# A constant 512-column bf16 matmul on TensorE in front of each aggregation of the first graph pass

**Profile.** The page is one execution under the profiler, slowest core; times in us unless marked ns, Lnnn a source line. Parts: engine busy times, 40 slices in busy tenths (PEclk is TensorE's granted clock), DMA queues, the critical chain, the costliest instruction groups (busy, mean ns, idle before and its releaser), DMA issues. The chain is left out here.

```text
span 5030.6 us, 69620 instructions
## 1 busy us (share of the span) xinstructions
PE 3815.6 (76%) x16281; PEld 2776.1 (55%) x16282; DVE 3056.2 (61%) x7623; ACT 1860.0 (37%) x5073; POOL 2456.8 (49%) x2442
## 2 busy tenths in 40 slices
PE   6977777777777669957955666666664359999998
PEld 3555555555555458847733444444443347777776
DVE  3289989888989756661065777777777761111111
ACT  1434444444444213311224555555553303333332
POOL 2176666666666430001167777777772403333332
PEclk8989999999999889977986777777786579999999
DMA  2566655555655232211184444444442441111111
GB/s 72 181 188 169 170 163 167 162 165 166 168 167 167 67 109 88 90 48 43 45 269 106 109 109 109 109 108 109 109 105 80 129 140 31 31 31 31 31 31 27
DMA packets 316127, 553.65 MB, mean 110 GB/s; under 512 B 63430, under 2 KB 213782, under 8 KB 315856
## 3 DMA queue, kind: packets, MB, share of 16 engines
q0 software_dynamic: 137120, 388.63, 29.3%
q1 hardware_dynamic: 178736, 161.98, 10.5%
HBM read 459.75 MB, written 90.62 MB: 109 GB/s over the span
## 5 line engine op out<-in xcount | busy, mean ns | idle before, releaser
L427 POOL DMA_INDIRECT attend_ring<-kv_rows,all_step_src x880 | 856.7, 974 | 453.7 <-PE attend_ps_agg L468 226.5
L942 POOL DMA_INDIRECT edge_ring<-head_rows,all_step_src x880 | 875.0, 994 | 286.3 <-issue 177.3
L978 PE MATMUL edge_ps_agg<-edge_msg,edge_sel 128*128 128x264 f32 x1760 | 664.9, 496 | 298.6 <-DVE graph_acc L1283 175.6
L468 PE MATMUL attend_ps_agg<-attend_msg,attend_sel 128*128 128x264 f32 x1760 | 575.2, 427 | 179.5 <-DVE graph_qa L785 141.1
L978 PEld LDWEIGHTS edge_ps_agg<-edge_msg,edge_sel 128*128 128x128 f32 x1760 | 382.8, 239 | 425.9 <-DVE edge_msg L1271 216.2
L2813 DVE TENSOR_TENSOR moe_gl<-moe_ps_h,moe_act 128x341 f32<-128x341 f32 x210 | 107.8, 513 | 776.4 <-PE moe_ps_h L2731 776.4
L452 PE MATMUL attend_ps_q<-graph_qa,attend_sel_t 128*128 x1760 | 514.6, 421 | 5.6 <-DVE attend_prod L680 5.3
L2731 PE MATMUL moe_ps_h<-experts_w,moe_xt 128*128 x1680 | 501.4, 451 | 0.6 <-ACT moe_xt L2762 0.6
L468 PEld LDWEIGHTS attend_ps_agg<-attend_msg,attend_sel 128*128 128x128 f32 x1760 | 315.0, 199 | 337.4 <-DVE graph_qa L785 190.4
L785 DVE SCALAR_TENSOR_TENSOR graph_qa<-graph_qa,all_step_same,attend_ps_agg 128x264 f32 x880 | 421.9, 479 | 67.4 <-PE attend_ps_agg L468 35.1
L2685 POOL DMA_INDIRECT out<-moe_y,moe_to_row x105 | 166.6, 1587 | 579.9 <-ACT moe_y L2771 568.0
(11 more groups left out here) (424 smaller groups left out, 6415.8 us busy)
## 6 DMA issues: line engine op xcount, KB each, us to landing
attend_ring<-kv_rows,all_step_src POOLq DMA_INDIRECT x880
edge_ring<-head_rows,all_step_src POOLq DMA_INDIRECT x880
kv_rows<-qkv_kv SPq DMA_DIRECT2D x25, 512.0 KB, 2.9
experts_w<-in_w_t SPq DMA_DIRECT2D x16, 682.0 KB
attend_mask<-run_starts SPq DMA_DIRECT2D x440, 8.1 KB
edge_mask<-run_starts SPq DMA_DIRECT2D x440, 8.1 KB
head_rows<-hds_hh SPq DMA_DIRECT2D x25, 264.0 KB, 6.1
qkv_x<-in_x SPq DMA_DIRECT2D x25, 256.0 KB, 3.3
```

The costliest lines, as they stand in the source:

```text
L427: nc.gpsimd.indirect_dma_start(ring[:, step % RING1, :], None, g.kv_rows, bass.IndirectOffsetOnAxis(g.step_src[:, step:step + 1], 0)).then ...
L468: nc.tensor.matmul(ps_agg[i % SUM_BANKS][:, 0:AGG], sel[:, q % 2, u % QU, :], msg[:, q % 2, u % QU, :], start=True, stop=True).then_inc(s_ ...
L942: nc.gpsimd.indirect_dma_start(ring[:, n % slots, u, :], None, g.head_rows, bass.IndirectOffsetOnAxis(g.step_src[:, step:step + 1], 0)).th ...
L978: nc.tensor.matmul(ps_agg[i % BANKS][:, 0:AGG], sel[:, q % 2, u % QU, :], msg[:, q % 2, u % QU, :], start=True, stop=True).then_inc(s_agg, 1)
```

**Old kernel.**

- time, median of 3 (lowest to highest): 5034.13 us (5032.38 to 5036.28)
- profiled execution: time, span: 5032.7 us, 5030.6 us
- from 1100 to 1300 us, busy of 200 us: TensorE, VectorE, ScalarE, GpSimd: 155.14, 178.45, 85.84, 135.44 us
- mean granted TensorE clock from 1100 to 1300 us: 0.91 of full speed
- TensorE's waits for VectorE's add (L785) before L468, 400 to 1600 us: 120.9 us in 138 waits
- VectorE's waits from 400 to 1600 us, all for PE: 32.2 us (L481 row transposes), 27.3 us (aggregations), 17.3 us (L486 carries)

**Computes.**

```python
Q, K, V = ((h @ W).reshape(n, H, HD) for W in (Wq, Wk, Wv))
score = jnp.einsum('ehd,ehd->eh', K[src], Q[dst]) / np.sqrt(HD) + edge_bias
m = jax.ops.segment_max(score, dst, num_segments=n)
ex = jnp.exp(score - m[dst])
denom = jax.ops.segment_sum(ex, dst, num_segments=n)
attn = ex / denom[dst]
out = jax.ops.segment_sum(attn[:, :, None] * V[src], dst, num_segments=n)
```

**Modification.** Ahead of each aggregation TensorE multiplies a constant bf16 tile of zeros, 128x512, by a constant 128x128 bf16 matrix, and writes the result into the bank that the aggregation then overwrites. For this the wait on the bank (`s_add`) moves ahead of the waits on the one-hot tile, the denominators and the messages. One memset and one more count of a start-up semaphore are added before the pass.

```diff
+        busy = m.sb("busy", [P, 512], BF16)
...
-            sp.wait_ge(s_made, 2)
+            sp.wait_ge(s_made, 3)
...
             def add_up(b, *steps):
                 for u in steps:
                     q, i = u // QU, b * CH + u
+                    if i >= SUM_BANKS:
+                        pe.wait_ge(s_add, i - SUM_BANKS + 1)
+                    nc.tensor.matmul(ps_agg[i % SUM_BANKS][:], g.lane_feat[:], busy[:], start=True, stop=True)
                     if u % QU == 0:
                         pe.wait_ge(s_rs, b * quarters + q + 1)
                         pe.wait_ge(s_den, b * quarters + q + 1)
...
                         pe.wait_ge(s_msg, b * PAIRS_DVE + u // 2 + 1)
-                    if i >= SUM_BANKS:
-                        pe.wait_ge(s_add, i - SUM_BANKS + 1)
                     nc.tensor.matmul(ps_agg[i % SUM_BANKS][:, 0:AGG], sel[:, q % 2, u % QU, :], msg[:, q % 2, u % QU, :],
                                      start=True, stop=True).then_inc(s_agg, 1)
...
             nc.vector.memset(keep[:], NEG).then_inc(s_made, 1)
-            v.wait_ge(s_made, 2)
+            nc.vector.memset(busy[:], 0.0).then_inc(s_made, 1)
+            v.wait_ge(s_made, 3)
```

More of the change, by code:

```diff
@@ L500, in _ @@
             pe.wait_ge(s_set, SET_OPS)
-            pe.wait_ge(s_made, 2)
+            pe.wait_ge(s_made, 3)
             place_t(0, 0)
```

**Outcome.** Change in run time: +1.1%.

The changed kernel took 5091.83 us (median of 7, 5083.22 to 5107.94) against 5035.21 us (median of 8) before: the ratio is 1.0114, 95% interval 1.0099 to 1.0129. It is 57 us slower, above the range.

The account below looks back on a forecast made before the run. The prediction took VectorE to bound the first graph's pass. It summed 5034 us + 52 us for the added matmuls - 46 us from fewer slow clock phases = 5040 us, range 4998 to 5085.

Parts of the forecast that it names:

- VectorE bounds the pass: First graph's pass, where the change acts: VectorE was taken as the bound, busy 178 of 200 us, TensorE 155.
- a 512-column matmul costs TensorE 0.22 us: Each of 880 added matmuls at the full clock; 194 us of TensorE time, 3.5 us a turn, much of it in waits.
- the added work costs 0.9 to 1.0 us a turn: Over the 55 turns of the first graph's pass: some 52 us more in all, if the clock stays as it is.
- 0.7 us at the last add: End of a turn: matmuls ahead of steps 14 and 15, and some earlier lag, put off VectorE's last add by 0.7 us.
- 0.2 us at the row transposes: Row transposes, behind the aggregations of steps 0 and 1, were to come 0.2 us later each turn.
- about 70% of the slow clock stretches go and give back 46 us: First graph's pass: added work makes TensorE busier around its longest idle stretches, so most 1.2 GHz phases go, saving 46 us.
- a pass wholly at 2.4 GHz would save 1.2 us a turn: First graph's pass: 0.84 us from mean to better turn plus a remaining 0.4 us; 66 us in all.
- each slow stretch costs the same whatever else is added: Implied in the clock estimate: about 70% of slow phases gone was taken to return 46 of the 66 us.
- The strongest way to the other side: Clock at 2.4 GHz throughout returns 66 us, TensorE's lag partly absorbed, 35 us of cost: 5003 us; faster had chance 0.37.

**Why the prediction was wrong.**

A turn is one pass of the three stages, from one score of VectorE to the next; a slow stretch is one in which TensorE's granted clock is 1.2 GHz.

The main cause of the measured 57 us: at the full 2.4 GHz clock a turn of the pass became 1.19 us longer (24.63 to 25.82 us), some 61 us over the 51 turns between the first and the last score that were counted, because constant matmuls stand in parts of the turn where VectorE, which bounds the pass, waits for TensorE; and the clock gave back next to nothing, 0.08 us a turn, 4 us. With the constant matmuls ahead of steps 0 to 6 alone the kernel took 5039.14 us, no more than before (ratio 1.0009), and with those ahead of steps 7 to 15 alone 5112.54 us (1.0155). VectorE's waits for aggregations from 400 to 1600 us were 27.3 us before and 61.8 us in the changed kernel; with steps 0 to 6 alone they were 23.9 us and with steps 7 to 15 alone 62.0 us.

The forecast was 52 us of cost less 46 us from the clock, 6 us in all. In the same terms the runs have 61 us less 4 us. So most of the miss, 42 us, is the clock's term, and 9 us are the cost's.

- **That VectorE bounds the pass, and that a 512-column matmul costs TensorE 0.22 us: right.** With two of them, ahead of steps 14 and 15, VectorE's last add waited 0.95 us in place of 0.52. The Trainium skill ("TensorE: Matmul & The Clock Gate", "Back-to-back issue gap") has 518 cycles for the isolated gap behind a warm 512-column matmul, 0.216 us at 2.4 GHz, and the trace agrees.
- **That the added work costs 0.9 to 1.0 us a turn: right in kind, sized too low.** It was 1.19 us. I had 0.7 us at the last add and 0.2 us at the row transposes. Measured in single turns at the full clock were 0.51 us more at the last add (0.52 to 1.03 us), 0.28 us at the row transposes, and 0.39 us that I had no term for, in front of the add of step 8: TensorE comes to steps 7 and 8 late, after its pause for the weights, and the matmuls ahead of them put off that aggregation. Averaged over the turns without a slow stretch the three grew by 0.49, 0.22 and 0.37 us, 1.08 of the 1.19 us. The wait of step 8's add was 0.39 us in the mean turn with the matmuls of steps 7 to 15 alone, and there was none with those of steps 0 to 6 or of 14 and 15 alone. The moved wait on the bank also stood at nothing in the forecast, without a reason: with the wait moved and no constant matmul at all the kernel took 5051.35 us, some 14 us more than the kernel before beside it (ratio 1.0028), with 0.22 us in front of the row transposes in a turn at the full clock.
- **That about 70% of the slow clock stretches go and give back 46 us: this step failed.** The slow stretches fell from 57 to 40 in 51 turns, 30%, and each cost 1.41 us in place of 1.05, so that they cost 1.10 us a turn for 1.18 before: 4 us came back over the pass. The reason given was that the added work makes TensorE busier around the pauses. At one of them it held in part: at the pause for the bank (1.5 to 2.1 us) the slow stretches fell from 32 to 15 of 51 turns. Behind the pause for the scores (1.20 us) they stayed, 23 before and 25 after. No constant matmul stood in either pause: those of the change come behind the scores' transpose or wait for the bank first, so they run after the pause. With the scores' pause filled by five more of them, not one stretch began behind it, and the kernel took 5059.63 us, 32 us less than the changed one, though 24 in place of 15 now began at the bank's. By "HAM oscillation — how this bites in real kernels" on the Trainium skill's page "TensorE: Matmul & The Clock Gate", a wait between bursts of matmuls drops the clock and the next burst starts cold, each time round the loop. The trace agrees in kind, with four query matmuls in 1.91 us behind such a pause and 1.03 us elsewhere; but the page's waits are for a DMA and last about 3 to 5 us, while here pauses of 1.2 to 2.1 us were followed by it, in some turns and not in each, and the measurement decides.
- **That a pass wholly at 2.4 GHz would save 1.2 us a turn: near the 1.18 measured, in part by luck.** I had put the mean turn 0.84 us above a better turn of 25.24 us, and that turn 0.4 us above one at the full clock. Over 51 turns the first gap was 0.57 us (25.81 us) and the second 0.61 us (24.63 us); the two errors cancel.
- **That each slow stretch costs the same whatever else is added: not so.** With the row transposes 0.28 us late at the full clock already, a slow stretch in front of them finds VectorE with no time in hand. A turn whose only slow stretch lies behind the scores' pause was 1.16 us longer than one without (25.79 for 24.63 us), and in the changed kernel 1.57 us (27.39 for 25.82 us). With the constant matmuls of steps 0 to 6 alone it was 1.54 us, so those at the turn's end are not what makes it dearer. The wait for the row transposes was at most 1.71 us in a turn and is now up to 1.97 us. This cause of the rise from 1.05 to 1.41 us is read from the traces, and no run isolates it.
- **The strongest way to the other side,** 5003 us with the clock at 2.4 GHz throughout, did not come near: even with the scores' pause filled, 24 slow stretches remained.

What stays open: why moving the wait alone should raise the slow stretches at the bank's pause (44 for 32, in one trace that ran 12 us above its kernel's median), and why 128-column matmuls ahead of the same steps did not lower them (42), where 512-column ones did (15). TensorE has a third pause of about that length in each turn, for the weights (0.8 to 1.7 us, median 1.25 before and 1.33 after), and two slow stretches before and none after began at it; so the length of a pause alone does not tell whether the clock falls, and no run shows what does. The slow stretches recur at one place of the turn for several turns and then leave it, as in seven turns in a row of 27.0 to 27.3 us with the wait moved; so their number may hang on the turn's length, but no run varied that by itself. The cost in front of the add of step 8 was not run alone.

**What to carry to other kernels.**

Filler for TensorE belongs into its pauses: it must be free to start when the pause starts, so it may not wait for what the pause waits for. Filler in a bank that the consumer has just to release runs after the pause. Here such filler did keep some slow stretches away (with it ahead of steps 0 to 6 alone the kernel took 5039.14 us, and 5051.35 us with its wait but no filler), but that did not pay for the rest of it. Look first at the stretches that run with no pause up to a wait of the bounding engine; there even two matmuls of 0.22 us a turn cost their full time in every turn. Count the slow stretches and the turn without one separately, since the mean clock of the pass (0.92 before, 0.95 after) looked better while the kernel became slower.

**What the runs showed of the hardware that was not expected.**

- A bf16 matmul of 128 columns, with its own weights, between fp32 aggregations cost TensorE 0.11 us, and one of 512 columns 0.22 us: a quarter of the columns, half of the time. On the Trainium skill's page "TensorE: Matmul & The Clock Gate", "Back-to-back issue gap", the spacing of such pairs is set by the weight load as well as by the matmul, and more at 128 columns. The trace agrees in kind; the page's sustained figures for such pairs, about 81 and 131 ns, are smaller than the 0.11 and 0.22 us here, and the measurement decides.
- A pause of TensorE of 1.2 us for the scores was followed by a fall of the granted clock to 1.2 GHz in about half of the turns (25 of 51 in the changed kernel), and in none once five matmuls filled it. A pause of 1.3 us for the weights, in the same turns, was followed by none.
- Moving a satisfied wait ahead of three others, with nothing else, went with a first aggregation 0.15 us later in the turn, and cost 14 us over the kernel. Why the order matters is not shown.
